# Second MLP's weights split inside the attention, batch 0's Q/K products in two tiles, and the last normalisations in another order

**Profiler page.** The page is one execution under the profiler, slowest core; times in us unless marked ns, Lnnn a source line. Parts: engine busy times, 40 slices in busy tenths (PEclk is TensorE's granted clock), DMA queues, the critical chain, the costliest instruction groups (busy, mean ns, idle before and its releaser), DMA issues.

```text
span 979.8 us, 12529 instructions
## 1 busy us (share of the span) xinstructions
PE 894.7 (91%) x4692; PEld 508.6 (52%) x4692; DVE 642.3 (66%) x1113; ACT 433.8 (44%) x768; POOL 228.2 (23%) x384
## 2 busy tenths in 40 slices
PE   3698899999989898789997897999999999999993
PEld 0357698965446444578876354333343333333342
DVE  6697777743111511476382488899999999999457
ACT  1020323233323123233332121788878888887760
POOL 2722121210000200031021036023233332323411
PEclk9789899999999998899999798999999999999998
DMA  9332300020000000000006773022404143100102
GB/s 331 143 130 92 127 1 1 1 90 1 1 0 1 0 1 1 0 1 1 1 33 167 191 202 123 2 52 50 83 20 83 39 77 68 36 19 19 35 11 76
DMA packets 27835, 56.56 MB, mean 58 GB/s; under 512 B 6970, under 2 KB 14636, under 8 KB 27518
## 3 DMA queue, kind: packets, MB, share of 16 engines
q1 hardware_dynamic: 21056, 43.62, 17.0%
q0 software_dynamic: 6720, 12.15, 4.2%
HBM read 38.48 MB, written 14.91 MB: 54 GB/s over the span
## 4 chain that ended last, share of the span: by engine, by line
PE 82%; DVE 9%; ACT 3%; DMA 3%; issue 2%; POOL 0%; SPq 0%; DVEq 0%; ACTq 0%
PE PA L1267 13%; PE PA L1278 13%; PE PD L1107 9%; PE PA L1085 9%; PE PD L1249 6%; PE PA L1021 6%; PE PA L1160 6%; PE PD L1133 5%; PE PD L1030 3%; PE PA L1013 2%; DVE ST L1462 2%; PE PD L935 2%; PE PD L1021 1%; PE PD L1334 1%; DMA WQ<-in_l_w 1%
## 5 line engine op out<-in xcount | busy, mean ns | idle before, releaser
L1740 DVE TENSOR_REDUCE NMX<-PD 128x2 f32<-128x1024 f32 x256 | 302.2, 1220 | 28.4 <-PE PD L1249 23.9
L917 ACT ACTIVATE R<-PA 128x512 f32<-128x512 f32 x512 | 267.0, 602 | 69.7 <-PE PA L1267 67.9
L1267 PE MATMUL PA<-STKR 50*128 50x512 f32 x512 | 184.3, 451 | 3.5 <-ACT R L917 2.5
L1267 PEld LDWEIGHTS PA<-STKR 50*128 50x128 f32 x512 | 82.3, 186 | 151.3 <-ACT R L917 140.9
L1249 PE MATMUL PD<-STKR 48*128 48x512 f32 x512 | 149.6, 457 | 8.9 <-DMA STKR<-qk_terms 5.4
L1107 PE MATMUL PD<-WHR,HSR 128*128 128x256 f32 x512 | 96.2, 287 | 2.6 <-DVE WLR L1631 2.6
L847 ACT ACTIVATE R<-PA,VEC 128x512 f32<-128x512 f32 x64 | 43.8, 688 | 119.7 <-PE PA L1085 100.2
L1085 PE MATMUL PA<-XSR,WHR 128*128 128x512 f32 x256 | 83.9, 410 | 12.2 <-issue 5.3
L1107 PEld LDWEIGHTS PD<-WHR,HSR 128*128 128x128 f32 x512 | 82.9, 193 | 8.3 <-DVE WLR L1631 3.4
L1249 PEld LDWEIGHTS PD<-STKR 48*128 48x128 f32 x512 | 61.1, 187 | 35.1 <-issue 16.2
L1107 PE MATMUL PD<-WLR,HSR 128*128 128x256 f32 x256 | 72.9, 285 | 0.0
(11 more groups left out here) (245 smaller groups left out, 1103.3 us busy)
## 6 DMA issues: line engine op xcount, KB each, us to landing
STKR<-qk_terms SPq DMA_DIRECT2D x32, 384.0 KB, 8.7
R<-in_l_w SPq DMA_DIRECT2D x8, 1024.0 KB, 5.7
W<-in_w SPq DMA_DIRECT2D x4, 1024.0 KB, 10.0
qk_terms<-PARTS SPq DMA_DIRECT2D x8, 512.0 KB, 3.0
qk_terms<-PARTS POOLq DMA_DIRECT2D x8, 512.0 KB, 3.5
R<-in_wcond SPq DMA_DIRECT2D x1, 3584.0 KB, 11.4
S<-row_reciprocals POOLq DMA_DIRECT2D x56, 64.0 KB, 2.1
X<-in_x SPq DMA_DIRECT2D x4, 512.0 KB, 13.4
```

Of the source, the lines that this page charges most:

```text
L917: act.activation(PB[:, n % 2, j, :], PA[:, e % NEB, :], ACT.Exp).then_inc(s_exp3, 1)
L1267: pe.matmul(PA[:, e % NEB, :], KS[rows, slot(gg), jj, kt * P:(kt + 1) * P], QS[rows, slot(gg), jj, c * HALF:(c + 1) * HALF], start=True, s ...
L1740: ve.tensor_reduce(out, PD[:, o:o + NROW, :], axis=AX_X, op=ALU.max, negate=True).then_inc(s_mred, 1)
```

**Starting point.**

| what | value |
|---|---|
| time, median of 3 | 977.03 us |
| profiled execution: its own time / span | 981.65 us / 979.8 us |
| PE (TensorE matmul) busy | 894.7 us, 91% |
| DVE (VectorE) busy | 642.3 us, 66% |
| ACT (ScalarE) busy | 433.8 us, 44% |
| POOL (GpSimd) busy | 228.2 us, 23% |
| mean granted TensorE clock | 0.957 |
| chain that ended last | PE 82%, DVE 9%, ACT 3%, DMA 3%, issue 2% |

**Computes.**

```python
# layer 1, single-head attention, then the second MLP
h = film(rmsnorm(x, norm1_w), cond, film1_w, film1_b)
Q, K, V = h @ q_w + q_b, h @ k_w + k_b, h @ v_w + v_b
attn = softmax(einsum('bnd,bmd->bnm', Q, K) * D ** -0.5)
x = x + (einsum('bnm,bmd->bnd', attn, V) @ proj_w + proj_b)
h = film(rmsnorm(x, norm2_w), cond, film2_w, film2_b)
x = x + gelu(h @ mlp_w1 + mlp_b1) @ mlp_w2 + mlp_b2
...
# layer 2 is the low-rank adapter; layer 3, 16 heads of 16
h = sln(x)                      # gamma * ln(x) + beta
q, k, v = split(h @ Wqkv.T + bqkv)
att = softmax(einsum('bhqd,bhkd->bhqk', q, k)) / D ** 0.5
out = einsum('bhqk,bhkd->bhqd', att, v) @ Wp.T + bp
h1 = out + x
return sln(h1) + h1
```

**Change tried.** It does three things. The attention's last output products and their copies become a stage of their own, ao, and both splits of the second MLP's weights (ws 2 and ws 3) come ahead of batch 1's on ScalarE and VectorE. Their high parts now lie where Q and K of the first attention lay, and wait for its last scores; the stack and the padded V of the last attention change places for that. Batch 0's first four Q/K products of the last attention come in two pairs, after two blocks of the MLP, where they came one after each of four. At the end, the statistics leave stage p3 and become a stage, st; batch 0's first half is normalised some steps earlier, and the statistics of batch 1's first half come after the last heads' copies.

```diff
 SCHED += mlps(0, "m", {0: [None, ("ws", 1), ("yn", 1)]}, {NTILE - 1: [("h0", 0)]}) + [("h0", 1), ("lb", 0)]
-SCHED += [("n1", 0), ("qkv", 0), ("att", 0), ("n1", 1), ("qkv", 1), ("pr", 0), ("pn", 0), ("att", 1), ("ws", 2)]
-SCHED += mlps(1, "n2", {0: [None, ("pr", 1), ("ws", 3), ("pn", 1)], },
+SCHED += [("n1", 0), ("qkv", 0), ("att", 0), ("ao", 0), ("n1", 1), ("qkv", 1), ("pr", 0), ("pn", 0), ("att", 1), ("ws", 2), ("ws", 3), ("ao", 1)]
+SCHED += mlps(1, "n2", {0: [None, ("pr", 1), ("pn", 1)], },
               {NTILE: [("x2", 0)], NTILE + 1: [("a1", 0)], NTILE + 2: [("g", 0)], NTILE + 3: [("a2", 0)], NTILE + 4: [("f2", 0)],
-               NTILE + 5: [("fn", 0)], NTILE + 7: [("n3", 0), ("qk3", 0)], NTILE + 8: [("qk3", 1)],
-               NTILE + 9: [("qk3", 2)], NTILE + 10: [("qk3", 3)]})
+               NTILE + 5: [("fn", 0)], NTILE + 7: [("n3", 0), ("qk3", 0), ("qk3", 1)],
+               NTILE + 8: [("qk3", 2), ("qk3", 3)]})
 SCHED = [x for x in SCHED if x]
 SCHED += [("x2", 1), ("qk3", 4), ("mx", 0), ("a1", 1), ("qk3", 5), ("mx", 1), ("g", 1), ("qk3", 6), ("mx", 2), ("a2", 1), ("qk3", 7),
           ("mx", 3), ("f2", 1), ("v3", 0), ("mx", 4), ("v3", 1), ("mx", 5), ("v3", 2), ("fn", 1), ("v3", 3), ("mx", 6), ("mx", 7), ("n3", 1)]
@@ -130,16 +131,18 @@
 SCHED += [("mx", n) for n in range(EARLY + 4, LEAD)]
 assert UNIT == EARLY
 AFTER = {SOLO + 2 * j + i: [(("p3a", "p3")[i], j)] for j in range(TWO - 1) for i in range(2)}
+AFTER[SOLO + TWO - 1] += [("st", 0), ("end", 0)]
+AFTER[SOLO + TWO] += [("eh", 0)]
 AFTER[SOLO + TWO + 1] += [("hd", NUNIT - 2)]
 AFTER[SOLO + TWO + 2] = [("hx", NUNIT - 2), ("p3a", TWO - 1)]
-AFTER[SOLO + TWO + 3] = [("p3", TWO - 1), ("end", 0), ("eh", 0), ("eh", 1)]
+AFTER[SOLO + TWO + 3] = [("p3", TWO - 1), ("st", 1), ("eh", 1)]
 AFTER[SOLO + TWO + 4] = [("p3a", TWO), ("p3", TWO)]
 AFTER[SOLO + TWO + 5] = [("p3a", TWO + 1), ("p3", TWO + 1)]
 assert max(AFTER) < NSTEP - 1 and SOLO + TWO > NT * (NUNIT - 1)
 for n in range(NSTEP):
     SCHED += [("step", n)] + AFTER.get(n, [])
-SCHED += [("hd", NUNIT - 1), ("hx", NUNIT - 1), ("eh", NC)]
-SCHED += [(part, TWO + j) for j in range(TWO // NC, TWO) for part in ("p3a", "p3")] + [("end", 1), ("eh", NC + 1)]
+SCHED += [("hd", NUNIT - 1), ("hx", NUNIT - 1), ("st", NC), ("eh", NC)]
+SCHED += [(part, TWO + j) for j in range(TWO // NC, TWO) for part in ("p3a", "p3")] + [("st", NC + 1), ("end", 1), ("eh", NC + 1)]
...
     if stage == "att":
         jobs = []
         for c in range(NC):
-            jobs += [(b, "p", c * TPC + t, s) for t in range(TPC) for s in range(2)] + [(b, "o", c, k) for k in range(KB)]
+            jobs += [(b, "p", c * TPC + t, s) for t in range(TPC) for s in range(2)]
+            jobs += [(b, "o", c, k) for k in range(KB)] if c < NC - 1 else []
         return jobs
+    if stage == "ao":
+        return [(b, "o", NC - 1, k) for k in range(KB)]
...
             R0, XN0, WA0, C20 = 8192, 33024, 37120, 41216
-            STKR = at("STKR", R0, [P, NSLOT * 4096])
+            STKR = at("STKR", R0, [P, NPLACE * 4096])
...
-        WH = [[a[:, w * KB * FF:(w + 1) * KB * FF] for w in range(2)] for a in (WHR0, WHR1)]
+        WH = [[a[:, w * KB * FF:(w + 1) * KB * FF] for w in range(2)] for a in (WHR0, WHR0)]
...
-              for a in (R[:, 16384:20480], W12[:, :, :].rearrange("p w n -> p (w n)"))]
+              for a in (R[:, 8192:12288], W12[:, :, :].rearrange("p w n -> p (w n)"))]
...
-            return (gg + NSLOT - 1) % NSLOT
+            return (NPLACE - 1, 0, 1)[gg % NSLOT]
...
-                    act.wait_ge(s_afull, AJ[(1, "o", NC - 1, KB - 1)] + 1)
+                    act.wait_ge(s_sfull, B * NT)
...
+            def heads_out1(b, c):
+                for k in range(KB):
+                    act.activation(OT[b][:, k, c * HALF:(c + 1) * HALF], bank(b, "o", c, k), ACT.Copy).then_inc(s_aev, 1)
...
-                    if t % TPC == TPC - 1:
-                        c = t // TPC
-                        for k in range(KB):
-                            act.activation(OT[b][:, k, c * HALF:(c + 1) * HALF], bank(b, "o", c, k),
-                                           ACT.Copy).then_inc(s_aev, 1)
+                    if t % TPC == TPC - 1 and t < NT - 1:
+                        heads_out1(b, t // TPC)
...
+            def times_v1(b, c):
+                evacuated(pe, b, "p", (c + 1) * TPC - 1, 1)
+                for k in range(KB):
+                    o = abank(b, "o", c, k)
+                    for kt in range(NT):
+                        m = pe.matmul(o, V[:, kt, k * P:(k + 1) * P], PT[:, kt, :], start=(kt == 0), stop=(kt == NT - 1))
+                    m.then_inc(s_afull, 1)
...
-                if j % 2:
-                    ve.wait_ge(s_dev, sd[0])
-                    stats(b, lambda h: None, [j // 2])
+
+            def last_stats(part):
+                b, h = divmod(part, NC)
+                ve.wait_ge(s_dev, DJ[(b, "p3", 2 * h + 1)] + 1)
+                stats(b, lambda h: None, [h])
```

More of the change, by code:

```diff
@@ L49 @@
 NSLOT = 3
+NPLACE = 5
 NEB = 3
@@ L255, in build @@
             WHR0 = half("WHR0", 2 * KB * FF)
-            half("GAP", 16384 - 8192 - 2 * KB * FF)
-            WHR1 = half("WHR1", 2 * KB * FF)
         with ExitStack() as rounded:
@@ L362, in build @@
         Y8 = R[:, 13824:13824 + 2 * QTOK].rearrange("p (s t) -> p s t", s=2)
-        STK = STKR[:, :].rearrange("p (s w j t) -> p s w j t", s=NSLOT, w=2, j=JJ)
+        STK = STKR[:, :].rearrange("p (s w j t) -> p s w j t", s=NPLACE, w=2, j=JJ)
         QS, KS = STK[:, :, 0], STK[:, :, 1]
@@ L923, in _ @@
                  "u0": hidden("u0", ACT.Gelu_apprx_tanh, "b1", 0), "u1": hidden("u1", ACT.Gelu, "mb1", 1),
-                 "qkv": qkv, "att": att, "x2": copied("x2", lambda b: X2T[b]), "a1": rank_rows("a1", 0), "a2": rank_rows("a2", 1),
+                 "qkv": qkv, "att": att, "ao": lambda b: heads_out1(b, NC - 1), "x2": copied("x2", lambda b: X2T[b]), "a1": rank_rows("a1", 0), "a2": rank_rows("a2", 1),
                  "f2": skip("f2"),
@@ L1153, in att @@
                         scores(t + 2)
[L1154 to L1162, removed]
+                    if t % TPC == TPC - 1 and t < NT - 1:
+                        times_v1(b, t // TPC)
                 hold["d"] = lambda: pe.wait_ge(s_exp1, (b + 1) * NT)
@@ L1354, in _ @@
                  "m": turn("m", lambda b: XN[:, b], "y0"), "u0": up("u0", 0, "m"), "d0": mlp_down("w20", "h0", 0),
-                 "n1": turn("n1", lambda b: XN[:, b], "h0"), "qkv": qkv, "att": att, "pr": pr,
+                 "n1": turn("n1", lambda b: XN[:, b], "h0"), "qkv": qkv, "att": att, "ao": lambda b: times_v1(b, NC - 1), "pr": pr,
                  "n2": turn("n2", lambda b: XN[:, b], "pr"), "u1": up("u1", 1, "n2"), "d1": mlp_down("w21", "h1", 1),
@@ L1811, in _ @@
                  "f2": f2, "fn": lambda b: normalise("f2", b, True), "qk3": qk3, "v3": v3, "mx": reduce_max,
-                 "tm": turned_max, "step": step, "hd": heads_turned, "hx": heads_back, "p3": p3, "eh": end_half})
+                 "tm": turned_max, "step": step, "hd": heads_turned, "hx": heads_back, "p3": p3, "st": last_stats, "eh": end_half})
             assert sd[0] == len(DJ)
```

**Effect.** New time over old: 0.9849, so faster.

The changed kernel takes 963.05 us (median of 4 runs, 962.37 to 966.24); the kernel before, measured again beside it, 978.16 us (976.93 to 981.84). The ratio is 0.9849, with a 95% interval of 0.9819 to 0.9879: 15 us less. Forecast were 966 us and a range of 961.5 to 971.5.

The account below looks back on a forecast made before the run. TensorE was taken to set the pace except where it halts for another engine. Gains of 3.5 + 2.6 + 2 + 2.9 + 0.2 = 11.2 us took 977.0 to 965.8 us; predicted 966, between 961.5 and 971.5.

Parts of the forecast that it names:

- the heads' halt: TensorE's 5.44 us wait before the first product of a group of heads, forecast to shrink by 2.9 us through paired Q/K products.
- The halts: Three TensorE waits where the change acts, 5.24, 2.57 and 5.44 us, forecast to lose 3.5, 2.6 and 2.9 us.
- the halt before the second MLP's first product: TensorE's 5.24 us wait on late-split weights, forecast to keep 1.7 us for the input's copies and splits; 3.5 us gained.
- the one before the first down product: TensorE's 2.57 us wait in the second MLP on late-split weights, forecast to go whole; 2.6 us gained.
- The slow running: TensorE at granted clock 0.50 and 0.57 behind the weights' two halts, about 3.5 us; 2 us expected back.
- The end: Last heads' reciprocal wait of 2.44 us shrinks, but batch 1's statistics move behind the heads' copy and cancel it; 0.2 us.
- The way to a slower kernel: ScalarE's copies delay attention's output and pairs make TensorE wait for VectorE in the MLP: about 981 us; slower given 0.02.

**Why the prediction was right, and where it was too small.**

**The cause.** The kernel became 15 us faster, 978.2 to 963.05, since TensorE, which sets the pace, stands still less and runs at half its clock less often behind those halts. The early split of the second MLP's weights is the main cause: with it alone undone the kernel took 973.55 us, 10.5 more. The pairs of Q/K products are the second: with them undone 967.54 us, 4.5 more. The new order at the end is worth nothing: with it undone 963.35 us. The three sum to 15.3, but they are not parts of one sum: with either of the first two undone, the trace has slow running in the same stretch, behind the halt before the first product of a group of heads (the heads' halt below). Against a longer series of the kernel before, 976.6 us over 19 runs, the gain is 13.5 us; so 13.5 to 15 us is what there is to explain.

**The halts, right.** The prediction said that the halt before the second MLP's first product would go from 5.24 us to 1.7, the one before the first down product would go whole, and the one before the heads' first product would shrink by 2.9 us. The trace has 1.92, none, and 2.98 where 5.44 was, so 2.5 us off. The copies and subtractions, 3.74 us on ScalarE and 4.49 on VectorE, fit beneath the 14 us of the attention's last output products, and ScalarE still waited 3.6 us for the next of them. The halts' length sums to 3.3 + 2.6 + 2.5 = 8.4 us. What the third lacks is in the load of the stacked Q and K that ends it: it took 11.00 us in the changed kernel and 10.40 before. In the kernel with the weights split late, which has the pairs too, the load took 10.45 us and the halt 2.43, 3.0 less than before.

**The slow running, the step that was mis-sized.** The prediction gave the weights 2 us of returned clock, of the 3.5 us that it read in two stretches at 0.50 and 0.57, and the pairs none. Slow running is a stretch's time less its halt, compared between the two traces. Behind the weights' two halts it is 3.0 us less after the change, so there the 2 us were nearly right (the first stretch was read for 3.5 us, and the clock was still 0.69 over the 4 us behind it). Behind the heads' halt it is 5.4 us less where nothing was counted, and in the last attention's first steps 1.8 us more. So about 6.6 us came back where 2 were counted, and with the halts' 8.4 that is the 15 us; by the longer series of before, 13.5 less 8.4, it is 5.1. Either way it is the term that makes the gain larger than the 11.2 us forecast, and the halts fell 0.6 us short of the 9.0 counted. The stretch behind the third halt was in the profile before: granted clock 0.66 over 18 us, 68 matmuls where 89 run at 0.94. It was not asked for, because that halt was priced by its length alone.

**The clock behind the heads' halt does not go by its length.** From the first product of a group of heads to the turning of batch 1's last normed input, TensorE has the same work in every kernel here:

| kernel | halt before, us | the stretch, us |
|---|---|---|
| before | 5.44 | 33.3 |
| changed | 2.98 | 27.9 |
| changed, old order at the end | 2.55 | 27.9 |
| changed, only the second matrix split late | 3.04 | 29.5 |
| changed, both matrices split late | 2.43 | 32.4 |
| changed, Q/K products one by one | 5.41 | 33.0 |
| before, halts filled to their length | filled | 27.9 |

The clock was 1.00 over the 15 us behind the halts of 2.98 and 2.55 us, and 0.72 over 18 us behind the one of 2.43. So a part of what the early weights are worth arises here, behind a halt that they hardly touch: of the 9.8 us between the trace with both splits late and the changed kernel's, 5.9 are the two halts, 2.1 slow running behind them, 4.5 this stretch, and 2.7 go the other way. Why the clock fell in one and not in the other is open.

**That the clock does it, and not chance.** In the kernel before, TensorE's three halts were filled with products that nobody uses, as long as the halts themselves. All waits stayed, work was added, and the time fell from 976.33 to 968.88 us (ratio 0.9916, interval 0.9891 to 0.9941); the clock behind the first halt was 1.00 where it had been 0.50. In that kernel the 7.45 us are clock alone. The change gets 5 to 6.6 us of clock back, since two shorter halts are left in it. The Trainium skill (TensorE: Matmul & The Clock Gate, "What's actually happening") says that half rate is the default and that activity releases it. The trace agrees: 0.50 behind an idle 5.24 us, 1.00 behind the same time filled with work that nobody uses.

**The end, right in its sum.** The prediction said that the wait for the last heads' reciprocal would shrink, but that the statistics of batch 1's first half would follow the heads' copy on VectorE and cancel it, 0.2 us in all. The wait went from 2.44 to 0.81 us. From the first turning of the last heads to the end of the span it was 21.0 us before (958.78 to 979.8) and is 20.9 after (940.09 to 961.0). The prediction put the shorter wait down to a normalisation of batch 0 that leaves the queue; the statistics account for it alone. In the trace before, VectorE had nothing else left when the last heads had been turned, at 959.44 us, and had those statistics and their aggregation from 959.40 to 961.22, ahead of the reciprocal. So the same 1.8 us went from one side of the wait to the other. This is the chain of waits behind the last heads' copy after the change, with the statistics in VectorE's way:

```profile
942.24 0.71 DVE XT L1789
942.97 1.42 DVE ST L1468 x4
944.38 0.02 issue
944.41 0.39 DVE MV L1471 x4
944.80 0.02 issue
944.82 1.68 DVE XN L1805 x4
```

TensorE even ran its last 16 products in 3.69 us where they took 5.38 before, and it did not matter, since VectorE, not TensorE, ends last there.

**The way to a slower kernel** that the prediction named, that ScalarE's copies would hold back the attention's output or the pairs make TensorE wait for VectorE in the MLP, did not come: neither wait is in the trace.

**What stays open.** What sets the clock behind a halt of 2.4 to 3 us, since its length does not. How the pairs' 4.5 us part into halt and clock is rough: their four runs reach from 967.02 to 971.81 us. The clock also falls where the change does nothing, in one execution and not in the next: the attention's 32 output products took 16.98 us in the profiled execution before and 14.00 in the one after. Part of the 18.8 us between the two spans is that, so the medians carry the judgement and not the two traces' difference.

**What to carry to other kernels.**

Price a halt of the engine that sets the pace by its length and by the granted clock behind it: ask for the clock over the 15 to 20 us that follow each wait before writing the sum, also behind a halt that the change only moves (here 5.4 us hung on such a stretch). Work with no input from the running stage, such as splitting the next stage's weights, belongs beneath a stretch where only TensorE works; it costs a place in memory, and here that came from exchanging two buffers. Here, moving work of the engine that ends last from before a wait to behind it gained nothing: 963.35 us with the old order, 963.05 with the new one.

**What the runs showed of the hardware.**

- A halt of 2.6 us could be followed by half the clock: 0.57 over 4 us in the kernel before, 0.59 over 3.6 us with the second matrix late. Such a halt cost more than its length: 4.5 us for one of 2.6.
- The length of a short halt did not settle the clock behind it. Halts of 2.98 and 2.55 us (the changed kernel, and the one with the old order at the end) were followed by 1.00 over 15 us, one of 2.43 us (both matrices late) by 0.72 over 18 us.
- A halt of 1.92 us went both ways. In the changed kernel the clock behind it was 0.70 over 3.7 us and the 32 projections behind took 8.74 us; with the second matrix split late the same halt was followed by 1.00 and they took 7.07.
- Products that nobody uses kept the clock up. In the kernel before with its halts filled to their length the 32 projections took 7.07 us too, and the kernel gained 7.45 us by doing more.
- A 128x512 product of plain fp32 operands is two instructions of 0.43 us here: 11 of them were 22 in the trace and 9.6 us.
